# A graph network on one core: 28 of the 196 edge blocks of SAGE layers two and three as a dense product of edge counts, and the gathered rows as three bf16 pieces

**Profile.** The page is one execution under the profiler, slowest core; times in us unless marked ns, Lnnn a source line. Parts: engine busy times, 40 slices in busy tenths (PEclk is TensorE's granted clock), DMA queues, the critical chain, the costliest instruction groups (busy, mean ns, idle before and its releaser), DMA issues. The chain is left out here.

```text
span 4304.6 us, 75196 instructions
## 1 busy us (share of the span) xinstructions
PE 3249.4 (75%) x13726; PEld 2352.6 (55%) x13729; DVE 2146.0 (50%) x6078; ACT 488.0 (11%) x1111; POOL 3020.8 (70%) x3154
## 2 busy tenths in 40 slices
PE   3677777777777777777788878777777777776798
PEld 2555555555555555555555556555655555555544
DVE  6433333333333333333455545545577777777733
ACT  4000000000000000000101101101011111111122
POOL 5777777777777777777777777776777777777200
PEclk9888899898888888988999999999888888898999
DMA  6444434434344344344444444445655555555311
GB/s 204 128 129 124 125 105 125 125 105 143 105 125 125 105 125 125 110 120 127 131 139 136 142 136 138 141 136 156 161 146 157 148 156 148 160 146 139 127 60 60
DMA packets 284795, 563.69 MB, mean 131 GB/s; under 512 B 104637, under 2 KB 176132, under 8 KB 279690
## 3 DMA queue, kind: packets, MB, share of 16 engines
q0 software_dynamic: 150528, 414.45, 33.9%
q10 hardware_dynamic: 70180, 89.46, 6.3%
q1 hardware_dynamic: 63974, 58.59, 4.5%
HBM read 487.19 MB, written 73.45 MB: 130 GB/s over the span
## 5 line engine op out<-in xcount | busy, mean ns | idle before, releaser
L763 POOL DMA_INDIRECT arena<-h_table,idx_v x2292 | 2174.5, 949 | 725.2 <-issue 694.3
L895 PE MATMUL banks<-arena 128*128 x5856 | 1538.3, 419 | 644.4 <-SPq L790 525.8
L895 PEld LDWEIGHTS banks<-arena 128*128 128x128 f32 x5856 | 1166.0, 207 | 983.1 <-issue 801.7
L842 DVE TENSOR_SCALAR arena<-iota_t,dst_e 128x128 f32<-128x128 f32 x2928 | 844.1, 309 | 841.0 <-PE banks L895 595.8
L1278 POOL DMA_INDIRECT arena<-vs_table,idx_v x764 | 764.9, 1001 | 232.7 <-issue 227.3
L1496 PE MATMUL banks<-arena 128*128 x1952 | 519.1, 416 | 53.3 <-DVE arena L1840 53.3
L1496 PEld LDWEIGHTS banks<-arena 128*128 128x128 f32 x1952 | 366.0, 199 | 193.4 <-issue 121.0
L948 DVE TENSOR_SCALAR small<-banks 128x1 f32<-128x1 f32 x147 | 23.2, 158 | 625.6 <-PE banks L897 625.6
L916 PE MATMUL banks<-arena,lhs 128*128 128x256 f32 x1176 | 326.2, 425 | 5.4 <-ACT lhs L1016 0.2
L1016 ACT ACTIVATE lhs<-banks 128x512 f32<-128x512 f32 x147 | 87.8, 597 | 2085.1 <-PE banks L907 2084.9
L916 PEld LDWEIGHTS banks<-arena,lhs 128*128 128x128 f32 x1176 | 231.8, 208 | 96.4 <-ACT lhs L1016 63.8
(11 more groups left out here) (263 smaller groups left out, 2457.3 us busy)
## 6 DMA issues: line engine op xcount, KB each, us to landing
arena<-h_table,idx_v POOLq DMA_INDIRECT x2292
arena<-dst_dram SPq DMA_DIRECT2D x14, 1792.0 KB
arena<-vs_table,idx_v POOLq DMA_INDIRECT x764
h_table<-arena ACTq DMA_DIRECT2D x11, 1024.0 KB, 7.4
h_early<-arena ACTq DMA_DIRECT2D x10, 1024.0 KB
vs_table<-arena ACTq DMA_DIRECT2D x49, 132.0 KB, 2.8
x_dram<-arena ACTq DMA_DIRECT2D x49, 128.0 KB
hln_dram<-arena ACTq DMA_DIRECT2D x49, 128.0 KB
```

What stands on the lines that cost most here:

```text
L763: pool.indirect_dma_start(ring[:, s * BJ + j, 0:width], None, table, bass.IndirectOffsetOnAxis(idx_v[:, half, n * BJ + j:n * BJ + j + 1], ...
L842: dve.tensor_scalar(onehot[:, j, :], iota_t[:], dst_e[:, bass.ds(b * BJ + j, 1)], None, ALU.is_equal).then_inc(W["onehot_made"], 1)
L895: pe.matmul(agg[:, 0:D + 1], onehot[:, j, :], ring[:, (b % SLOTS) * BJ + j, 0:D + 1], start=False, stop=False).then_inc(W["onehot_used"], 1)
```

**Starting point.**

| | before |
|---|---|
| time, median of 3 (us) | 4309.29 (4309.26 to 4310.02) |
| profiled execution: own time / span (us) | 4306.47 / 4304.6 |
| PE busy | 3249.4 us, 75% |
| DVE busy | 2146.0 us, 50% |
| ACT busy | 488.0 us, 11% |
| POOL (GpSimd) busy | 3020.8 us, 70% |
| gathers of SAGE tables, POOL L763 | 2174.5 us in 2292 instructions, 949 ns each |
| granted TensorE clock, 200 to 2000 us (layers one and two) | 0.86 to 0.91 of full speed in stretches of 200 to 400 us |
| granted TensorE clock, 2200 to 3000 us (layer three) | 0.96 to 0.97 |

**Task.**

```python
def _sage_layer(x, src, dst, inv_deg, W_self, W_neigh, b):
    agg = jax.ops.segment_sum(x[src], dst, num_segments=N_NODES)
    mean = agg * inv_deg[:, None]
    return x @ W_self + mean @ W_neigh + b
h = jnp.maximum(_layernorm(x, axis=-1), 0.0)
h = jax.nn.relu(_sage_layer(h, src, dst, inv_deg, W0_self, W0_neigh, b0))
h = jax.nn.relu(_sage_layer(h, src, dst, inv_deg, W1_self, W1_neigh, b1))
x = x + _sage_layer(h, src, dst, inv_deg, W2_self, W2_neigh, b2)
...                      # GAT-like attention (8 heads) on the same edges
alpha = jax.nn.leaky_relu(s[src] + s[dst], NEG_SLOPE)
attn = jax.ops.segment_sum(Vh[src] * a[:, :, None], dst, num_segments=N)
...                      # residual, batch norm, feed-forward, batch norm, residual
```

**Change tried.** In layer one, beside its own work, the kernel picks 28 blocks whose destinations lie within 41 consecutive nodes. Between node tiles 8 and 24 of layer one it builds, from one-hot matrices in bf16, how often each of the 6,250 sources feeds each of the 28 x 41 destinations (1,148 columns of counts), and stores that in DRAM as int16. While the last tiles of layer one are worked, and again in layer two, each finished node tile is multiplied by its counts (nine fp32 products of 128 columns by 256) into five PSUM banks that stay open for the whole layer; the 1,148 sums, three blocks' worth of rows, are kept in SBUF as "virtual" blocks of the next layer and are spread to the node tiles by one-hots as the gathered blocks are. Layers two and three then gather 168 blocks. A table row of these layers is 1,536 bytes: a leading bf16 piece, a middle one and a rest; three bf16 matmuls with one bf16 one-hot take the place of one fp32 matmul. ScalarE and VectorE split each finished tile, and its store is issued tile by tile. The degree is taken from layer one only.

```diff
+COUNT_W = 41
+TABLES_AT, PICK_AT, LATE_AT, COUNT_FROM = 3, 5, 7, 8
...
+    NC = NB // SLOTS
+    NB2 = NB - NC
+    NV = -(-NC * COUNT_W // BE)
+    NX = NB2 + NV
+    CCOLS = NC * COUNT_W
+    CSLOTS = -(-CCOLS // P)
...
+    tables = [dram("h_table0", (NP, D))] + [dram(f"h_table{i}", (NP, PW)) for i in range(1, 3)]
+    early_tables = [None] + [dram(f"h_early{i}", (NP, PW)) for i in range(1, 3)]
     x1_dram = dram("x1_dram", (P, NT, D))
     hln_dram = dram("hln_dram", (NT + LOADS_BEHIND, P, D))
...
+        def count_block_vector(dve, i):
+            for j in range(BJ):
+                at = bass.ds(i * BJ + j, 1)
+                dve.wait_ge(counted, i * BJ + (COUNTED + j - 1))
+                dve.tensor_scalar(low_hot[j % 2], count_iota[:, 0, 0:P], count_low[:, at], None, ALU.is_equal).then_inc(coded, 1)
...
+            pe.wait_ge(counts_taken, i + TAKEN)
+            for j in range(BJ):
+                pe.wait_ge(coded, i * (2 * BJ) + (CODED + 2 * j + 2))
+                for n in range(0, HOT_W, BE):
+                    to = min(n + BE, HOT_W)
+                    last = pe.matmul(banks[:, 4 + n // BE, 0:to - n], low_hot[j % 2], count_hot[j % 2][:, n:to], start=j == 0, stop=j == BJ - 1)
...
+        def count_block_scalar(act, q, c):
...
+                apart(act)
+            act.activation(count_stage[:, :, c * COUNT_W:(c + 1) * COUNT_W],
+                           banks[:, 4:8, :].rearrange("p b n -> p (b n)")[:, 0:NT * COUNT_W].rearrange("p (t w) -> p t w", w=COUNT_W),
+                           ACT.Copy).then_inc(counts_taken, 1)
...
+            s = m * 2 + half
+            act.wait_ge(counts_in[half], m * 16 + (COUNTS_IN[half] + 16 + 16 * l * ((NT + 1) // 2 - half)))
+            act.wait_ge(counts_used, s + (COUNTS_USED + l * NT - 1))
+            apart(act)
+            act.activation(counts[half], counts16[half], ACT.Copy).then_inc(counts_ready, 1)
+            if more:
+                act.wait_ge(counts_ready, s + (READY + l * NT + 1))
+                counts_load(act, s + 2, half)
...
+        def fold_tensor(pe, l, m, half):
+            s = m * 2 + half
+            pe.wait_ge(W["h_made"], since("h_made", l, s + 1))
+            pe.wait_ge(counts_ready, s + (READY + l * NT + 1))
+            apart(pe)
+            for c in range(CSLOTS):
+                n = min(P, CCOLS - c * P)
+                last = pe.matmul(banks[0:n, 3 + c // 2, c % 2 * D:c % 2 * D + D], counts[half][:, c * P:c * P + n], h_nodes[:, s, :],
+                                 start=False, stop=False)
+            last.then_inc(counts_used, 1)
...
+        def folded_rows_vector(dve, l):
+            dve.wait_ge(folded, FOLDED + l)
+            if l == 1 and CSLOTS < NV * BJ:
+                dve.memset(virtual[:, CSLOTS:NV * BJ, :], 0.0).then_inc(rows_folded, 1)
+            dve.tensor_copy(virtual[:, 0:CSLOTS, :],
+                            banks[:, 3:8, :].rearrange("p b n -> p (b n)")[:, 0:CSLOTS * D].rearrange("p (c d) -> p c d", d=D)
+                            ).then_inc(rows_folded, 1)
...
-            for b in range(LATE):
-                if b > 1:
-                    pe.wait_ge(late_added, 2 * ((l - 1) * LATE + b - 1))
+            pe.wait_ge(parts_made, parts_at(l - 1, NT))
+            pe.wait_ge(rows_folded, ROWS_FOLDED + l + (CSLOTS < NV * BJ))
+            for r in range(LATE * PARTS):
+                b, m = r // PARTS, r % PARTS
+                if r > 1:
+                    pe.wait_ge(late_added, 2 * ((l - 1) * LATE * PARTS + r - 1))
                 for j in range(BJ):
-                    last = pe.matmul(banks[:, late_banks(l, b)[j // 2], (j % 2) * D:(j % 2 + 1) * D],
-                                     late_rows[:, b, j * P:(j + 1) * P], h_nodes[:, NT - 1, :], start=True, stop=True)
+                    last = pe.matmul(banks[:, late_banks(l, r)[j // 2], (j % 2) * D:(j % 2 + 1) * D],
+                                     late_rows[:, b, j * P:(j + 1) * P], parts[:, (NT - 1) % 2, m, :], start=True, stop=True)
                 last.then_inc(late_found, 1)
...
+        def split_vector(dve, l, t):
+            hi, mid, lo = (parts[:, bass.ds(t % 2, 1), m, :].rearrange("p o d -> p (o d)") for m in range(PARTS))
+            dve.wait_ge(W["h_made"], since("h_made", l, t + 1))
+            dve.tensor_tensor(mid, h_nodes[:, t, :], hi, ALU.subtract).then_inc(part_step, 1)
+            dve.tensor_tensor(left_over, h_nodes[:, t, :], hi, ALU.subtract).then_inc(part_step, 1)
+            dve.wait_ge(part_step, PART_STEPS + 2 * (l * NT + t) + 2)
+            dve.tensor_tensor(lo, left_over, mid, ALU.subtract).then_inc(parts_made, 1)
...
                         for j in range(BJ):
                             pool.indirect_dma_start(ring[:, s * BJ + j, 0:width], None, table,
-                                                    bass.IndirectOffsetOnAxis(idx_v[:, half, n * BJ + j:n * BJ + j + 1], 0)
+                                                    bass.IndirectOffsetOnAxis(first_columns(half, n * BJ + j) if isinstance(i2, int) else
+                                                                              idx_v[:, half, n * BJ + j:n * BJ + j + 1], 0)
                                                     ).then_inc(landed[s], 16)
-            first_and_rest(pool, HALF, rounds)
+            first_and_rest(pool, HALVES[w], rounds)
...
+        def span_of(eng, t, h):
+            both = eng.value_load(span2[0:1, bass.ds(t * 2 + h, 1)], min_val=0, max_val=NX * NX - 1)
+            off = eng.value_load(offset2[0:1, bass.ds(t * 2 + h, 1)], min_val=0, max_val=PAIRS2)
+            return both % NX, both // NX, off
...
+            def of_block(b, off, to):
+                for j in range(BJ):
+                    dve.wait_ge(W["onehot_used"], pair_at("onehot_used", w, b, off, j + 1))
+                    dve.tensor_scalar(to[:, j, :], iota16, dst_e2[:, bass.ds(b * BJ + j, 1)], None,
+                                      ALU.is_equal).then_inc(W["onehot_made"], 1)
+            b0, b1, off = base_of_tile(dve, w, t)
+            dve.wait_ge(W["base_moved"], since("base_moved", w, t + 1))
+            apart(dve)
+            with dve.Fori(b0, b1 + 1) as b:
+                of_block(b, off, onehot)
+            if between is not None:
+                between()
+            b0, b1, off = span_of(dve, t, 1)
+            with dve.Fori(b0, b1 + 1) as b:
+                of_block(b, off, hot16)
...
+            def sums2(t):
+                wait(pe, W["mean_made"], since("mean_made", l, t))
+                pe.matmul(agg[:, 0:D], zeros[:, 0:P], zeros[:, 0:D], start=True, stop=False)
+                for h in range(2):
+                    b0, b1, off = span_of(pe, t, h)
+                    with pe.Fori(b0, b1 + 1) as b:
+                        pe.wait_ge(W["rows_ready"], since("rows_ready", l, b % NB2 + 1))
+                        at = b % SLOTS if h == 1 else within(pe, b - NB2, 0, NV - 1)
+                        for j in range(BJ):
+                            pe.wait_ge(W["onehot_made"], pair_at("onehot_made", l, b, off, j + 1))
+                            if h == 1:
+                                for m in range(PARTS):
+                                    last = pe.matmul(agg[:, 0:D], hot16[:, j, :], ring_parts[:, at * BJ + j, m, :], start=False, stop=False)
+                            else:
+                                last = pe.matmul(agg[:, 0:D], onehot[:, j, :], virtual[:, at * BJ + j, :], start=False, stop=False)
+                            last.then_inc(W["onehot_used"], 1)
+                pe.matmul(agg[:, 0:D], zeros[:, 0:P], zeros[:, 0:D], start=False, stop=True).then_inc(W["agg_done"], 1)
...
+                        step(q * 4 + (COUNT_FROM + r))
+                        for c in group_blocks(r):
+                            count_block_tensor(pe, q * COUNT_GROUP + c)
+                step(FOLD_FROM - 1)
+                pe.wait_ge(counts_taken, TAKEN + NC)
+                fold_open(pe)
+                with pe.Fori(FOLD_FROM, NT - 1) as t:
                     step(t)
+                    fold_tensor(pe, 0, t - FOLD_FROM, 0)
+                    fold_tensor(pe, 0, t - FOLD_FROM, 1)
+                fold_tensor(pe, 0, NT // 2 - 1, 0)
+                step(NT - 1)
+                fold_tensor(pe, 0, NT // 2 - 1, 1)
+                fold_tensor(pe, 0, NT // 2, 0)
+                fold_close(pe)
             elif l == 1:
-                first_and_rest(pe, NT, step)
+                step(0)
+                pe.wait_ge(late_added, 2 * LATE * PARTS)
+                fold_open(pe)
+                step(1)
...
             def step(t):
-                onehots(dve, l, t, *base_and_span(dve, l, t))
+                if l == 0:
+                    onehots(dve, l, t, *base_and_span(dve, l, t))
+                else:
+                    onehots2(dve, l, t)
+                if there(t - 1):
...
```

(127 more changed lines are left out.)

356 lines of the change are left out of this document (307 added, 49 removed).

**Effect.** The edit cost 11.0% of the run time.

The kernel became slower: 4783.3 us against 4309.3 us, a ratio of 1.110 (95% interval 1.109 to 1.111).

What follows compares the result with a forecast made beforehand. GpSimd's gathers bound layers one to three; after the change TensorE bounds layer two and GpSimd still layer three. Layer one +135, layer two -87, layer three -135, boundaries +35: -52, so 4257 us, range 4150 to 4390.

Steps and rivals of the forecast that it cites:

- the price of a column: Layers two and three: three bf16 products cost about 0.33 us, some 0.38 at a lower clock, against 0.54 and 0.49 before.
- Layer two, forecast 87 us less: Layer two: TensorE's tile goes from 15.8 to 18 to 19 us, over GpSimd's 17.2, giving 895 us.
- The rest of that sum: Layer two, per tile: fewer gathered columns -4.0 us, 4.2 virtual columns +2.2 us, nine fold products +4.8 us.
- The granted clock: Layer one: a busier TensorE, if its clock goes from 0.87 towards 0.96, takes back some 50 us.
- Layer three, forecast 135 us less: Layer three: without folds, and with 112 gathers dropped, it stays at GpSimd's pace, -135 us.
- needs 16.5 us and stays with GpSimd: Layer three: TensorE needs about 16.5 us a tile, under GpSimd's supply of 17.2 us.
- Layer one, forecast 135 us more: Layer one: count blocks, folds and table picking add about 400 us; waits, the ring and the clock leave +135.
- The folds: Layer one: 49 folds on TensorE at 4.3 to 4.8 us each.
- The picking of blocks and the tables moved ahead: Layer one: table picking adds some 25 us.
- The boundaries: Two layer boundaries: each gets a fold tail, a copy and twelve rounds of late rows instead of four, +35 us together.
- The strongest way to slower: All layers: clock stays 0.87, loop starts and hand-overs cost TensorE another microsecond per tile, 4420 us; slower had chance 0.29.

**Why the prediction was wrong.**

The prediction was 4257 us, a gain of 52; measured were 4783 us, a loss of 474.

**The main cause.** Three short bf16 products per gathered column cost TensorE more than the one fp32 product they replaced. In layer two a block of four columns took 2.65 us, 2.03 us of products and 0.62 us idle at the start of the next block, where TensorE's sequencer worked through a branch of 207 ns and three register steps, the most of it with no product left in flight; the fp32 products before the change ran through block starts at 0.48 us a column, with the same branch beside a product. With one fp32 product put back in place of the three, and the 1.5 KB rows, 168 gathered blocks, virtual blocks and folds all kept, the kernel took 4564 us instead of 4783, and a column in layer two 0.49 instead of 0.62 us at the same granted clock of 1.00. With VectorE's other work in layer three put behind the first gathered block as well, it took 4470 us. So 313 of the 474 us hang on these two. That the three products cost the time is shown by these runs. That it is the steps between columns and blocks that cost it is read from the trace, and borne out by a run with two of the three products left out, in which the idle time at a block start stayed (0.55 us against 0.61); no run took the steps themselves away.

**The step that failed: the price of a column.** The prediction set it to 0.33 to 0.38 us, three times half of the 0.22 us that a bf16 product of 512 columns took in a dense run of the kernel before. Measured was 0.62 us in layer two and 0.84 us in layer three with the idle time before them. In layer two half of the 0.24 us over the forecast is block starts (40.4/339 = 0.12 us a column), and half is the hand-over from one column to the next: inside a column the weight loads start 0.12 to 0.14 us apart, close to the 0.11 us that the forecast's price comes to for a product, but the next column's only 0.24 to 0.31 us after the last. The price of the product was about right; what stands between products was put at nothing. The Trainium skill, page "TensorE: Matmul & The Clock Gate", section "Back-to-back issue gap", says that the spacing in a stream of load and product pairs is set by both operations, and gives 262 cycles for an isolated product of 256 columns; at 2.4 GHz that is an estimate of 0.11 us. The 0.12 to 0.14 us inside a column are near it. The Trainium skill, page "Advanced Engine Details and Errata", section "Control Flow Timing", puts a compare-and-branch at about 108 ns; TensorE's took 207 ns here, and the measurement decides.

**Layer two, forecast 87 us less, measured 52 more.** The rest of that sum was set too high, which by luck hid part of the miss: with 0.62 us a column in place of 0.38 it would give 23 us a tile (18.8 + 17.6 x 0.24), and 20.9 were measured. The granted clock rose from 0.87 to 1.00 in this layer, which the forecast had set down to layer one alone. With the fp32 product the layer took 871 us, 78 less than the 950 before.

**Layer three, forecast 135 us less, measured 185 more.** The step "needs 16.5 us and stays with GpSimd" missed twice: by the column, and by what stands between. VectorE's norm and residual work had stood behind the one-hots of the first block, with four fp32 products to cover it; the change put it behind four virtual columns and ahead of a second set of register loads. TensorE waited 3.5 us there in every tile, 56 us in 16 tiles, and with the block starts and the virtual columns its idle time came to 5.5 us a tile ((76.3 + 17.4)/17); before the change it waited 1.6 us a tile for one-hots (31.7/20). Moving that work alone gave 61 us in the layer. Moving it with the fp32 product in place gave 100, and part of these is the clock: at 41 of the layer's 44 stops of over 3 us TensorE's granted clock fell to 1.2 GHz (0.91 over the layer), and with the work moved it held 1.00. GpSimd, freed of 112 gathers a layer, only waited longer: 117.0 us in 17 tiles.

**Layer one, forecast 135 us more, measured 199.** The folds cost TensorE about what was forecast, 4.2 us each and 194 us in the 23 tiles, yet these tiles grew by only 24 us: the folds filled 109 us in which TensorE had waited for rows, and the granted clock went from 0.90 to 1.00. The count blocks cost 119 us over 17 tiles, and 56 of these came from a cost that the prediction lacked: each of the four stores of the counts has 49 pieces of 574 bytes in each of 128 partitions, and the next DMA issue on ScalarE's queue then took 12 to 17 us, with TensorE idle behind ScalarE. With one long piece per partition the kernel took 4727 us instead of 4783. The Trainium skill, page "Perfetto Trace Analysis", section "Per-engine timelines", says that the profiled length of such an issue holds the wait for the descriptor generator and its use, and not the movement of the data; a 17.28 us issue of 192 KB beside a median of 0.35 us agrees with a wait behind the pieces of the large store. The picking of blocks and the tables moved ahead cost 56 us in the first eight tiles, where 25 had been set; 17 us of that is a single wait of TensorE for ScalarE, which itself waited 33 us for the store of the edges' destination numbers.

**The boundaries, forecast 35 us, measured 34.** Right.

**The strongest way to slower** named loop starts and hand-overs, at one microsecond a tile and 4420 us. That was the right mechanism, though at the wrong size and taken as the less likely case: in layer two block starts alone cost 0.6 us, 3.5 times a tile (66 in 19 tiles), and the hand-overs between columns as much again.

**What stays open.** With the fp32 product and the new order the kernel is still 160 us behind the one before. In that run layer one is 201 us longer than before, the two boundaries 32 and layer three 7 (956 us, where its gathers alone would take 842), and layer two 77 us shorter. The three remedies were not run together, and whether fp32 rows in the tables would also spare the splitting and a third of the bytes was not tried.

**What to carry to other kernels.**

Before a long product is split into shorter ones, look on the sequencer of the matrix engine at what stands between two of them (loads, register steps, waits, branches): where these take as long as the short product, as here, the array's saving is lost and every loop edge shows. When the engine that sets the pace is relieved, price the next one with rows of the same shape and loop, and ask what each wait of the old order had been hiding behind. A store of thousands of short pieces (6,272 here) can hold up the next issue on its queue for longer than a short stage of the work: 12 to 17 us here, in tiles of 20 to 27 us.

**What was not expected of the hardware.**

- With one product of three left, TensorE's granted clock fell from 1.00 to 0.77 in layer two and from 0.91 to 0.68 in layer three, while its busy time in layer two stayed at 349 of 400 us (351 before the two were left out). A product that was not touched took 650 ns an instruction instead of 392, and the gain was 278 us where 390 had been expected.
- A stop of 3.6 us in TensorE's work in front of a run of fp32 products was followed by a stretch, 2403 to 2409 us, with a granted clock of 0.50, and twelve columns from there took 8.47 us, 0.71 us each against 0.46 at 1.00.
- A 128x128 comparison of int16 into bf16 took 265 to 278 ns, against 312 ns for fp32 before, though one of 128x2016 took 747 ns: at this size the narrow types gained VectorE 34 to 47 ns.
- The time that an indirect gather holds GpSimd did not change with the row: 947 to 957 ns for 1,536 bytes against 948 ns for 1,024.
